# GpSimd adds the two key tiles of the probabilities, and the denominators' matmuls run over this sum

**Profiler page.** How to read it: one execution, slowest core, us unless ns; L and a number is a source line. 1 busy time by engine, 2 the same in 40 slices (tenths; PEclk the granted TensorE clock), 3 DMA queues, 4 the chain that set the end, 5 groups by cost and what they waited for, 6 DMA issues and landing times.

```text
span 1775.1 us, 38216 instructions
## 1 busy us (share of the span) xinstructions
PE 1638.6 (92%) x11332; PEld 1333.7 (75%) x11333; DVE 1051.4 (59%) x1634; ACT 683.0 (38%) x1053; POOL 795.0 (45%) x756
## 2 busy tenths in 40 slices
PE   5888999999999885888999898999999999999996
PEld 5666777777777673877999776778888887778785
DVE  4777777777776875479666533444444444444443
ACT  4556666666666565211211112222222222222221
POOL 1443443444434442105662114555556555555553
PEclk9999999999999997989999999999999999999999
DMA  4565565555565657232222527777888777877774
GB/s 186 179 218 202 195 211 205 207 190 190 189 208 181 232 212 281 86 93 97 82 75 69 197 69 168 179 179 181 206 210 177 184 183 180 183 182 178 179 178 60
DMA packets 104418, 304.46 MB, mean 172 GB/s; under 512 B 14480, under 2 KB 16528, under 8 KB 103824
## 3 DMA queue, kind: packets, MB, share of 16 engines
q1 hardware_dynamic: 72080, 226.81, 36.4%
q0 software_dynamic: 32256, 76.70, 23.1%
HBM read 573.74 MB, written 129.24 MB: 396 GB/s over the span
## 4 chain that ended last, share of the span: by engine, by line
PE 60%; DVE 12%; issue 11%; POOL 7%; ACT 4%; DMA 3%; SPq 1%; POOLq 0%; ACTq 0%; DVEq 0%
PE banks L63 51%; PE banks L1398 3%; POOL expert_part_low L276 3%; DVE probs L726 3%; DVE rec L733 2%; PE banks L387 2%; PE banks L1422 2%; POOL rstd L266 2%; ACT probs L536 1%; DMA expert_part<-in_w_experts 1%; ACT expert_part_high L575 1%; POOL o_t L281 1%; DMA expert_weights<-weights_low 1%; PE banks L372 1%; ACT probs L544 1%
## 5 line engine op out<-in xcount | busy, mean ns | idle before, releaser
L63 PE MATMUL banks<-expert_weights,rows_t 128*128 x1728 | 470.1, 409 | 12.5 <-DMA expert_weights<-weights_low 6.0
L63 PEld LDWEIGHTS banks<-expert_weights,rows_t 128*128 128x128 f32 x1728 | 305.2, 190 | 70.4 <-issue 19.6
L1342 POOL DMA_INDIRECT out_rows<-result,row_of_place x144 | 229.3, 1593 | 215.8 <-DVE result L1525 134.2
L726 DVE TENSOR_TENSOR probs<-probs,bound 128x1024 f32<-128x1024 f32 x128 | 193.9, 1556 | 105.9 <-ACT probs L536 105.6
L63 PE MATMUL banks<-expert_weights,hidden_t 128*128 x864 | 223.3, 394 | 1.2 <-DVE hidden_t L1517 1.2
L1327 POOL DMA_INDIRECT rows<-xn_rows,token_of_place x144 | 151.7, 1053 | 136.5 <-DMA out_rows<-shared_base 49.2
L63 PE MATMUL banks<-shared_tokens_split,shared_w 128*128 128x256 f32 x1536 | 195.1, 289 | 9.3 <-DVE shared_tokens_split L944 9.3
L63 PEld LDWEIGHTS banks<-shared_tokens_split,shared_w 128*128 128x128 f32 x1536 | 192.5, 197 | 13.2 <-DVE shared_tokens_split L944 10.6
L63 PEld LDWEIGHTS banks<-expert_weights,hidden_t 128*128 128x128 f32 x864 | 158.8, 188 | 42.0 <-issue 2.2
L276 POOL TENSOR_TENSOR expert_part_low<-expert_part,expert_part_high 128x1536 fp32r<-128x1536 f32 x36 | 142.3, 3952 | 92.7 <-ACT expert_part_high L575 92.7
L1525 DVE TENSOR_SCALAR result<-banks,rows 128x512 f32<-128x512 f32 x144 | 108.1, 751 | 111.6 <-PE banks L63 111.6
(11 more groups left out here) (179 smaller groups left out, 2398.0 us busy)
## 6 DMA issues: line engine op xcount, KB each, us to landing
expert_weights<-weights_high SPq DMA_DIRECT2D x144, 1536.0 KB
expert_weights<-weights_low SPq DMA_DIRECT2D x144, 1536.0 KB
expert_part<-in_w_experts SPq DMA_DIRECT2D x36, 768.0 KB, 6.0
weights_high<-expert_part_high SPq DMA_DIRECT2D x36, 768.0 KB, 3.3
weights_low<-expert_part_low SPq DMA_DIRECT2D x36, 768.0 KB, 4.0
ctx_in<-in_ctx_t SPq DMA_DIRECT2D x16, 512.0 KB, 4.1
x_in<-in_x SPq DMA_DIRECT2D x16, 512.0 KB, 6.0
x_res<-in_x SPq DMA_DIRECT2D x16, 512.0 KB, 7.7
```

The source lines that it names most:

```text
L63: instruction = nc.tensor.matmul(out, left, right, start=(first and n == 0 and k == 0), stop=(last and n == len(pairs) - 1 and k == 2))
L726: nc.vector.tensor_tensor(x, x, allowed, ALU.min).then_inc(masked, 1)
L1342: pool.indirect_dma_start(T["out"], bass.IndirectOffsetOnAxis(ap=plan["row"][:, b:b + 1], axis=0), result[:, b % 4, :], None, bounds_check ...
```

**Old kernel.**

| | before |
|---|---|
| median of 3 runs | 1773.47 us (1772.69 to 1783.15) |
| the profiled execution | 1776.8 us |
| its span | 1775.1 us |
| PE, busy in the span | 1638.6 us (92%) |
| DVE, busy | 1051.4 us (59%) |
| ACT, busy | 683.0 us (38%) |
| POOL, busy | 795.0 us (45%) |
| 50 to 640 us of the span: PE / DVE / ACT / POOL busy | 542.27 / 445.72 / 369.60 / 257.58 us |
| the same stretch: granted clock of PE | 0.99 |

**Task.**

```python
def sparse_norm(scores, nbias):
    t = jax.nn.relu(scores + nbias[0])
    t = t * t
    return t / (t.sum(-1, keepdims=True) + IEPS)          # IEPS = 1e-32

rq = (iQ @ Wq.T).reshape(b, q, H, ADIM)
kv = (iK @ Wkv.T).reshape(b, s, 2, H, ADIM)
rk, rv = (kv[:, :, 0], kv[:, :, 1])
scores = jnp.einsum('bqhd,bshd->bhqs', rq, rk) / sqrt(ADIM)
scores = jnp.where(mask[:, None, :, :], jnp.float32(-1e+32), scores)
attn = sparse_norm(scores, nbias)
o = jnp.einsum('bhqs,bshd->bqhd', attn, rv).reshape(b, q, H * ADIM)
return o @ Wo.T
```

**Patch.**

`sum_keys` is new on GpSimd: for each quarter two adds of 128x512 elements, key tile 0 and key tile 1 of two heads each, into a new SBUF tensor `key_sums`. The denominators' matmuls run once over this sum in place of twice over the two tiles. In GpSimd's order the first `expert_low` of an item moves from the start of the item to just behind `output_low(i, 0)`, and the second one from before `output_low(i, 2)` to behind it. On ScalarE the second `expert_high` moves from between `relu(i, 3)` and `square(i, 3)` to behind `output_high(i, 2)`.

```diff
@@ -276,6 +277,14 @@
             nc.gpsimd.tensor_tensor(part_low[:], part[:], part_high[:].bitcast(F32),
                                     ALU.subtract).then_inc(part_low_ready, 1)
 
+        def sum_keys(i, c):
+            at_least(pool, av_ready, 4 * i + c)
+            for pair in range(2):
+                at_least(pool, probs_ready, 8 * i + 2 * c + pair + 1)
+                heads = slice(2 * pair, 2 * pair + 2)
+                nc.gpsimd.tensor_tensor(key_sums[:, heads, :], probs[:, c % 2, heads, 0, :], probs[:, c % 2, heads, 1, :],
+                                        ALU.add).then_inc(keys_summed, 1)
+
         def output_low(i, c):
             at_least(pool, o_high, 4 * i + c + 1)
             nc.gpsimd.tensor_tensor(o_t[:, 1, c, :], o_all[:, c % 2, :], o_t[:, 0, c, :].bitcast(F32),
@@ -284,15 +293,19 @@
         def body(i, back=True, next1=True, next2=True):
             if next1:
                 context_low(i + 1)
-            expert_low(nth_half(i))
+            sum_keys(i, 0)
             if back:
                 inverse_std(1, i - 1, var2, eps2, rstd2)
+            sum_keys(i, 1)
             output_low(i, 0)
+            expert_low(nth_half(i))
+            sum_keys(i, 2)
             output_low(i, 1)
             if next2:
                 inverse_std(0, i + 2, var1, eps1, rstd1)
+            sum_keys(i, 3)
+            output_low(i, 2)
             expert_low(nth_half(i) + 1)
-            output_low(i, 2)
             output_low(i, 3)
             for n in range(2, len(halves(i))):
                 expert_low(nth_half(i) + n)
@@ -379,14 +392,16 @@
             at_least(pe, probs_ready, 8 * i + 2 * c + 2)
             at_least(pe, v_ready, ST * (i + 1))
             at_least(pe, o_ready, 4 * i + c)
-            for what in range(2):
-                for st in range(ST):
-                    for j in range(4):
-                        h = 4 * c + j
-                        left = ones[:] if what else v_nat[:, st, h * HEAD_DIM:(h + 1) * HEAD_DIM]
-                        last = nc.tensor.matmul(av[32 * j:32 * j + 32, what, :], left, probs[:, c % 2, j, st, :],
-                                                start=(st == 0), stop=(st == ST - 1), tile_position=(0, 32 * j),
-                                                skip_group_check=True)
+            for st in range(ST):
+                for j in range(4):
+                    h = 4 * c + j
+                    nc.tensor.matmul(av[32 * j:32 * j + 32, 0, :], v_nat[:, st, h * HEAD_DIM:(h + 1) * HEAD_DIM],
+                                     probs[:, c % 2, j, st, :], start=(st == 0), stop=(st == ST - 1),
+                                     tile_position=(0, 32 * j), skip_group_check=True)
+            at_least(pe, keys_summed, 8 * i + 2 * c + 2)
+            for j in range(4):
+                last = nc.tensor.matmul(av[32 * j:32 * j + 32, 1, :], ones[:], key_sums[:, j, :], start=True, stop=True,
+                                        tile_position=(0, 32 * j), skip_group_check=True)
             last.then_inc(av_ready, 1)
 
         def o_unit(j, t):
@@ -605,13 +620,13 @@
             if back:
                 gate_parts_out(j)
             relu(i, 3)
-            expert_high(nth_half(i) + 1)
             square(i, 3)
             if more:
                 queries_out(n, 1)
             if back:
                 gate_out(j)
             output_high(i, 2)
+            expert_high(nth_half(i) + 1)
             if more:
                 v_out(n, 0)
             else:
@@ -1631,7 +1646,7 @@
            ("all_ones", [P, P], F32), ("earlier", [P, P], F32), ("lanes", [P, P], F32), ("blocks", [P, BLOCKS], F32),
            ("token_parts", [P, NT, 2], F32), ("spare_row", [P, BLOCKS], F32), ("block_no", [1, BLOCKS], F32),
            ("adds_before", [1, BLOCKS], F32), ("spill", [P, D], F32), ("all_one", [P, E], F32), ("n_blocks", [P, E], F32),
-           ("block_ends", [P, E], F32))
+           ("block_ends", [P, E], F32), ("key_sums", [P, 4, S], F32))
     return sb
```

More of the change, by code:

```diff
@@ L85, in stage_attend @@
                         "spacer", "eps"))
+    key_sums = sb["key_sums"]
     xn, xn_t, q_t, k_t, v_nat, probs, den, rec, o_all, o_t, x1, xn2, xn2_t, part, part_high, part_low = (
@@ L110, in stage_attend @@
                          "gate_ready", "o_high", "part_high_ready"))
-    positive, probs_ready = sem("positive"), sem("probs_ready")
+    positive, probs_ready, keys_summed = sem("positive"), sem("probs_ready"), sem("keys_summed")
     w_low, xn_low, stats1, var1, xn_ready, stats2, var2, xn2_ready, x1_ready, bound_ready = (
```

**Forecast.** TensorE is busiest, but the path also runs through VectorE's masks and divides and GpSimd's power. Per item -1.05 - 0.6 + 3.3 = +1.6 us; over 13 to 15 items about +22 us, so 1795 us, range 1746 to 1815 us.

**After the run.** New time over old: 1.0271, so slower.

The changed kernel takes 1821.97 us (median of 4 runs, 1821.03 to 1830.93) against 1773.76 us of the kernel before: 1.0271 times as long, with an interval of 1.0223 to 1.0319, or 48.2 us more. It was forecast slower, at 1795 us in a range of 1746 to 1815 us; the time lies above the range, and the loss is more than twice the 22 us forecast.

The account below looks back on a forecast made before the run.

Parts of the forecast that it names:

- The collision: In the third quarter of an item, the moved `expert_low` starts just ahead of VectorE's mask, which stands still for 3.3 us.
- the same ScalarE step: One ScalarE step releases both `expert_low`, at 351.75 us of the item read, and the third quarter's mask, at 351.99.
- The forecast gain of 1.65 us an item: Path time saved in each attention item: 1.05 us from halving the denominators' matmuls and 0.6 us at the second quarter's mask.
- shorter matmuls in the first and the last quarter: Half of the denominators' matmuls go, 0.52 us a quarter; outside the two middle quarters about 1.05 us an item counts.
- freeing the second mask: In the second quarter, the mask is no longer held still by an `expert_low`; some 0.6 us of path goes.
- The sum for a middle item: Net change of one attention item: -1.05 - 0.6 + 3.3 = +1.6 us.
- multiplied by 13 to 15: The +1.6 us of one attention item, taken over 13 to 15 items, makes about +22 us for the whole kernel.
- the sums would be ready before TensorE asks: GpSimd's eight adds an item, 1.3 us each and 10.5 us together, should finish before TensorE needs them.

**Why the direction was right and the size wrong.**

**The main cause.** The new order of GpSimd's steps costs the time, not the work of the sums. With both moves and no sums the kernel took 1818.19 us, against 1821.97 us with the sums and 1773.76 us before. The larger part is the first `expert_low` of an item (GpSimd's subtraction of 128x1536 that makes the low part of the expert weights, 3.5 us), which now starts 0.27 us ahead of VectorE's third mask: the two masks of that quarter take 5.38 us in place of 2.36, on the path that sets the item's length. That move alone, without sums, made the kernel 1.0199 times as long (1805.18 us against 1773.07); the changed kernel with this one instruction cut to 96 of 1536 columns took 1773.89 us in its one run, and an item in the middle of the attention (items 3 to 11 of 16) took 39.5 us in place of 42.5 (40.4 before).

**The collision** was forecast: `expert_low` would start 0.24 us ahead of the third mask and hold it off. Forecast: 3.3 us an item. Measured: 3.0 us, in the changed kernel and between it and the kernel with the short instruction. Half of the 0.3 us lies in the forecast's sum: in the kernel before, a mask pair held off by an `expert_low` ended 2.2 us behind it, not 2.36, and so it does after. That the same ScalarE step releases both was misread: `output_low`, and `expert_low` behind it, wait for ScalarE's copy of quarter 0's high part, and the mask for the `relu` that follows that copy. As ScalarE takes the two in a row, the forecast start still held, 0.27 us ahead in place of 0.24. This is the Trainium skill's rule in "SBUF — State Buffer", section "Who interferes with whom": VectorE with two SBUF inputs and a GpSimd instruction that reads SBUF share a port, the one that issues first has it for its whole instruction, and the other blocks. The trace agrees in both directions: in the kernel before, an `expert_low` that met the fourth mask took 4.55 us in place of 3.51, and that mask its usual time.

**The forecast gain of 1.65 us an item** (1.05 us from shorter matmuls in the first and the last quarter, 0.6 us from freeing the second mask) came to 0.9 us. The freed mask gave its 0.67 us: from `attend` of quarter 0 to the third mask the kernel before took 7.96 us, and with both moves and no sums 7.29. The last quarter's matmuls shortened the stretch from its `attend` to the next item's first from 19.30 to 18.86 us, 0.44 in place of 0.52, as eight matmuls took 0.61 us where sixteen took 1.05. In the first quarter the sums gave nothing and took: 7.52 us to the third mask in place of 7.29, where 0.5 us less was forecast. The cause is in the timeline: the second norm's two scalings, which stand between the second mask and `divide`, met a sum and took 1.97 us in place of 0.98. The forecast took only the masks for exposed to GpSimd. By the same section of the Trainium skill a `tensor_scalar` between SBUF tensors can run in a mode that uses the shared ports and then contends. The trace shows the contention, though not the mode: one of the two scalings took 1.51 us, where the median before was 533 ns.

**The sum for a middle item** was therefore +1.6 us forecast, +2.1 us measured (3.0 - 0.67 - 0.44 + 0.23). Over items 2 to 11 it is 20.4 us. That this is near the 22 us forecast for the whole is luck: 22 us were meant for 13 to 15 items, and for these ten the forecast makes 16.5 us.

**The step that failed** is the next one: the middle item's figure was multiplied by 13 to 15 and taken for the whole, and what the moves do in the special items was put at nothing. Each item splits two halves of expert weights, and items 0, 1, 12 and 13 a third one; these four lose 21.7 us, 5.4 each. About 8.5 us of it is the same 2.1 us as in a middle item; the rest is a wait for data that the forecast lacked. Their third load starts only behind the second `expert_low`, which the change puts later, and ScalarE, with its steps in fixed order, waits for the data ahead of the next item's first `relu`: 14.3 us in the four items in place of 1.5. With the second `expert_low` and `expert_high` alone moved, a middle item stayed at 40.3 us, these waits took 14.4 us, and the kernel still took 1.0063 times as long (1783.89 us against 1773.07). The last item and its end lose 9.2 us: SyncE's queue issues the second load of the shared expert's tokens behind the store of the first `expert_low`, which went out at 21.1 us of that item in place of 9.6, and ScalarE waited 16.9 us for the tokens in place of 9.9. With the first move alone the same stretch lost 8.1 us. So the 51.1 us that the attention takes longer are some 29 us of the middle item's loss in fourteen items, 13 us of late third loads and 9 us at the end, where the forecast had only the first, at 22 us. Both of the others could have been looked for in the kernel before: the third half's steps are in the code of `halves`, and the order of SyncE's queue in its body.

**That the sums would be ready before TensorE asks** held in the changed kernel, where TensorE never waits for them. It holds by virtue of the moves: with the sums and the old order the kernel took 1886.25 us, 47.9 us for a middle item, as TensorE waited 2.89 and 2.22 us for two of the four sums.

**How the parts add up.** First move +35 us (1.99% of 1773.8), second +11 us, together 44 us measured for both; the sums add about 4 us on that, inside the intervals. The matmuls that the sums save, some 1.8 us in a middle item, are worth 0.4 us of its path, in the last quarter; the rest only lengthens TensorE's waits. Against it stand 0.5 us that the sums cost ahead of it: with them the third mask pair ends 12.90 us behind quarter 0's `attend`, without them 12.38. Whether the whole `expert_low` has a place where it meets neither a mask nor a sum was not tried.

**What to carry to other kernels.**

When a step is moved on GpSimd, look up what VectorE does at the new place: here the two-input mask and the scaling between SBUF tensors that started just behind a GpSimd instruction waited until it had ended, and an engine that is "half idle" so cost 3 us an item. Take each special item (first, last, those with extra work) by itself before multiplying a middle item's sum, and follow what a later step holds up in an in-order DMA queue. Work saved on the busiest engine counts only where the path runs over that engine: here 0.4 of 1.8 us.

**What the runs showed that was not expected.**

- TensorE's waits cost more than their length. With the sums in the old order it was busy 1.11 of 4 us around a wait, and in the 5 us behind it the granted clock was 0.66 on average, between its levels of 1.2 and 2.4 GHz: 24 matmuls took 4.63 us in place of 3.14. In the changed kernel the same happened behind the wait at 378 to 380 us (a granted clock of 0.72 from 382 to 388 us, and 4.46 us in place of 3.12), but was hidden, since `attend` of quarter 3 waited for VectorE anyway. The Trainium skill's page "TensorE: Matmul & The Clock Gate", "Part 1: The HAM clock gate", has the same two levels and a fall of the clock after idleness.
- A scaling of 128x512 f32 in SBUF on VectorE (median 533 ns before) is held off by GpSimd's adds as a mask is. Over all 32 of the second norm the median is 1426 ns in the changed kernel and the longest 1522; their mean is 1068 ns, so that about every second one is struck.
- With the collision taken away by the short instruction, the middle item was 0.9 us shorter than before and the attention still 5.4 us longer, since the late third loads stayed: the four items with one took 187.0 us in place of 174.3.
